# Four stage boundaries of a four-layer attention and expert kernel: queries copied inside SBUF, keys loaded ahead, a dense expert block with resident weights, later waits for stores

**Trace summary.** How to read it: one execution, slowest core, us unless ns; L and a number is a source line. 1 busy time by engine, 2 the same in 40 slices (tenths; PEclk the granted TensorE clock), 3 DMA queues, 4 the chain that set the end, 5 groups by cost and what they waited for, 6 DMA issues and landing times. The chain is left out here.

```text
span 1675.4 us, 30429 instructions
## 1 busy us (share of the span) xinstructions
PE 1389.0 (83%) x10166; PEld 743.0 (44%) x10166; DVE 1072.0 (64%) x3273; ACT 779.2 (47%) x1105; POOL 640.2 (38%) x433
## 2 busy tenths in 40 slices
PE   5999956549999999996238899996899669999982
PEld 3444345426666666664103333332666413333331
DVE  4878733266666666654957677763555687777735
ACT  3777721336666656652104455554233315555550
POOL 4666514316667666675422112201400342233000
PEclk9999967859999999997557999998799759999995
DMA  4666624435334323300063334300100133212000
GB/s 148 212 219 219 240 86 122 126 120 202 145 140 151 126 63 134 133 1 7 15 142 81 71 67 111 81 3 3 31 20 20 32 76 67 41 37 54 20 2 28
DMA packets 85514, 150.68 MB, mean 90 GB/s; under 512 B 18011, under 2 KB 57078, under 8 KB 81789
## 3 DMA queue, kind: packets, MB, share of 16 engines
q1 hardware_dynamic: 82262, 120.87, 25.3%
q10 hardware_dynamic: 1824, 25.17, 3.8%
q0 software_dynamic: 1296, 2.89, 0.6%
HBM read 99.95 MB, written 48.26 MB: 88 GB/s over the span
## 5 line engine op out<-in xcount | busy, mean ns | idle before, releaser
L1841 DVE CUSTOM_DVE_ANT_0 a_junk<-a_psM,a_madd 128x512 bf16<-128x512 f32 x512 | 332.1, 683 | 100.0 <-issue 97.2
L1787 ACT ACTIVATE a_probs<-a_psE 128x1024 f32<-128x1024 f32 x256 | 262.2, 1024 | 225.5 <-PE a_psE L1678 224.5
L2242 DVE TENSOR_REDUCE a_mx<-a_psM 128x1 f32<-128x512 f32 x236 | 148.2, 669 | 124.6 <-PE a_psM L2067 124.6
L1678 PE MATMUL a_psE<-a_maddT,res_identb 64*128 64x512 bf16 x1024 | 221.5, 388 | 2.1
L1655 PE MATMUL a_psM<-narrow_k_op,narrow_q_op 57*128 57x512 bf16 (+1 forms) x512 | 152.9, 415 | 58.8 <-DMA narrow_q_op<-a_qs 36.5
L190 POOL TENSOR_SCALAR res_xn<-res_X,res_mv,n_rstd 128x128 f32<-128x128 f32 x32 | 27.1, 854 | 402.3 <-DVE n_rstd L176 402.3
L2204 ACT ACTIVATE a_probs<-a_psE 128x1024 f32<-128x1024 f32 x128 | 130.9, 1025 | 85.2 <-PE a_psE L2089 81.8
L1689 PE MATMUL a_psO<-a_probs,narrow_values 128*32 128x256 f32 x2048 | 163.7, 393 | 2.7 <-ACT a_probs L1787 1.1
L2037 POOL TENSOR_TENSOR a_half_sum<-a_probs 128x1024 f32<-128x1024 f32 x64 | 150.9, 2357 | 33.1 <-ACT a_probs L2204 32.8
L2085 PE MATMUL a_psE<-a_qT,a_kT 64*128 64x256 f32 x1024 | 133.4, 380 | 0.0
L2101 PE MATMUL a_psO<-a_probs,a_values 128*64 128x256 f32 x1024 | 124.6, 385 | 0.8 <-ACT a_o_raw L2188 0.8
(11 more groups left out here) (333 smaller groups left out, 2541.3 us busy)
## 6 DMA issues: line engine op xcount, KB each, us to landing
wide_k<-a0a_k_stage SPq DMA_DIRECT2D x32, 512.0 KB, 3.1
wide_v<-a0a_v_stage SPq DMA_DIRECT2D x32, 512.0 KB, 4.3
a_k_part<-wide_k SPq DMA_DIRECT2D x64, 256.0 KB, 3.5
a_kT<-wide_k ACTq DMA_DIRECT2D x6, 2048.0 KB, 8.5
a_values<-wide_v ACTq DMA_DIRECT2D x6, 2048.0 KB, 8.8
keys<-a0a_parts SPq DMA_DIRECT2D x96, 64.0 KB, 2.0
narrow_k_op<-keys SPq DMA_DIRECT2D x32, 192.0 KB
f0e_w<-in_L_W SPq DMA_DIRECT2D x16, 256.0 KB
```

The source lines that it names most:

```text
L1678: return pe.matmul(psE[s % 2][:, j, :, :], res.identb[group, :], maddT[r][group, s % 2 * 2:s % 2 * 2 + 2, :], start=False, stop=last, skip ...
L1787: act.activation(probs[:, head:head + 2, k:k + 2, :], psE[s % 2][:], ACT.Exp).then_inc(exped, 1)
L1841: dve.tensor_tensor_reduce(junk[j][:], psM[j][:], madd[r][:, t, :], 1.0, -3.0e38, ALU.add, ALU.max, mx[r][:, max_place(h, t):max_place(h, ...
L2242: dve.tensor_reduce(mx[r][:, at:at + 1], max_bank(2 * p + t, j, first), AX.X, ALU.max).then_inc(max_read, 1)
```

**Starting point.**

| what | value |
| --- | --- |
| time, median of 3 runs | 1673.1 us (1671.96 to 1673.65) |
| the profiled execution | 1677.28 us, span 1675.4 us |
| TensorE matmul / weight load busy | 1389.0 us (83%) / 743.0 us (44%) |
| VectorE / ScalarE / GpSimd busy | 1072.0 / 779.2 / 640.2 us |
| mean granted TensorE clock | 0.89 |
| first attention block: last ScalarE copy begins / last stores issued / next block's first matmul | 207.58 / 211.47 / 215.72 us |
| layer 2 attention: query matmuls begin / first chunk's parts cut / first score matmul | 839.75 / 843.85 / 866.00 us |
| layer 2 experts: norm's last copy ends / SyncE's first load / combine weights done / last mean and variance done | 1169.70 / 1170.17 / 1201.84 / 1321.07 us |
| layer 3 attention: query matmuls begin / first chunk's parts cut / first score matmul | 1330.40 / 1336.67 / 1350.32 us |

**Computes.**

```python
x = x + tanh(g_xattn[0]) * L0_attention(layernorm(x), ctx)       # 64 heads of width 2
x = x + tanh(g_ffn[0])   * L0_experts(layernorm(x))              # queued, 8 experts
x = x + tanh(g_xattn[1]) * L1_attention(layernorm(x), ctx)       # 16 heads of width 64
x = x + tanh(g_ffn[1])   * L1_int8(layernorm(x))
x = x + tanh(g_xattn[2]) * L2_attention(layernorm(x), ctx)       # 16 heads of width 8, slopes, mask
# layer 2 experts: one shared and 15 routed ones, the best 3 of a softmax
probs = softmax(xt @ router_W + router_b); top_p, top_i = top_k(probs, 3)
h  = relu(einsum('nd,edh->neh', xt, eW1) + eb1)
ye = einsum('neh,ehd->ned', h, eW2) + eb2
x = x + tanh(g_ffn[2]) * (shared(xt) + einsum('ned,ne->nd', ye, cw))
x = x + tanh(g_xattn[3]) * L3_attention(layernorm(x), ctx)       # 16 heads of width 8, masked
x = x + tanh(g_ffn[3])   * L3_ternary(layernorm(x))
```

**Change tried.** In the first attention the waits for the stores of keys and values move from the end of its block to SyncE's program in the next block, and the staging tiles live that long. In both narrow attentions the DRAM tensor of query parts is gone: twelve copies for each batch go from the parts in SBUF to the operand tile in SBUF. The keys of batch 0 are loaded in the stage before, on SyncE for layer 2 and on GpSimd's queue for layer 3. The prologue's memsets are cut into pieces, with those for the keys first, and SyncE's loop over the batches is unrolled. The layer 2 experts have all weights resident, loaded in four groups during the normalization before them, which also holds the router's matmuls between its transposes. TensorE runs three experts of hidden values ahead; the routing precedes every addition, GpSimd waits for it before it makes the masks, and the output bias is added beside expert 7.

```diff
@@ attend_layer0, project_out: stores of keys and values @@
+    k_stage = [outer.sb(f"k_stage{i}", [P, 2, S2]) for i in range(4)]
+    v_stage = [outer.sb(f"v_stage{i}", [P, WIDE_V]) for i in range(KT)]
+    parts = [outer.sb(f"parts{i}", [P, 3, CHUNK], BF16) for i in range(2)]
...
+        res.stores = [(s, 96) for s in k_stored] + [(s, 16) for s in wk_stored + wv_stored]
...
-                for l in range(2):
-                    sp.wait_ge(k_stored[l], 96 * n_chunks)
-                for g in range(W_PAIRS // 2):
-                    sp.wait_ge(wk_stored[g], 16 * n_chunks)
-                for k in range(KT):
-                    sp.wait_ge(wv_stored[k], 16 * n_chunks)
...
             sp.wait_ge(zeroed, 1)
             sp.dma_start(bo[0:1, :], io[bo_name].unsqueeze(0)).then_inc(w_in, 16)
+            for sem, count in res.stores:
+                sp.wait_ge(sem, count * (B * S2 // CHUNK))
             constants.sync(sp, io, constants_in)
@@ experts (removed, printed above), Router.tensor (removed) @@
...
@@ new router and new layer2_experts @@
+L2_EXPERTS, L2_LOADS = 16, 4
+class DenseRouter(SharedRouter):
+    def __init__(self, ph, io, res, combine):
+        super().__init__(ph, io, res, combine)
+        E = L2_EXPERTS
+        self.w1, self.w2 = ph.sb("w1", [P, E, D]), ph.sb("w2", [P, E, D])
+        self.b1, self.b2 = ph.sb("b1", [P, E]), ph.sb("b2", [E, D])
+        self.weights_in = [ph.sem(f"weights_in{g}") for g in range(L2_LOADS)]
+    def sync(self, sp):
+        super().sync(sp)
+        io, n = self.io, L2_EXPERTS // L2_LOADS
+        sp.dma_start(self.b1[:], io["L2_b1"]).then_inc(self.weights_in[0], 16)
+        sp.dma_start(self.b2[:], io["L2_b2"]).then_inc(self.weights_in[0], 16)
+        for g in range(L2_LOADS):
+            some = slice(n * g, n * g + n)
+            sp.dma_start(self.w1[:, some, :], io["L2_W1"][some].rearrange("e d h -> d e h")).then_inc(self.weights_in[g], 16)
+            sp.dma_start(self.w2[:, some, :], io["L2_W2"][some].rearrange("e h d -> h e d")).then_inc(self.weights_in[g], 16)
 def layer2_experts(nc, io, res):
-    E = 16
+    E = L2_EXPERTS
+    LEAD, H_RING, B2_TURN = 3, 3, 6
     with Phase(nc, "f2") as outer:
         combine = outer.sb("combine", [P, E, NTILE])
-        experts(nc, io, res, "f2e", E, D, ACT.Relu, (io["L2_W1"], io["L2_W2"]), io["L2_b1"], io["L2_b2"], combine,
-                router=lambda ph: SharedRouter(ph, io, res, combine),
-                beside=lambda ph: MaskConstants(ph, res.narrow, io))
+        router = DenseRouter(outer, io, res, combine)
+        norm_phase(nc, io, res, "n5", router=router)
+        with Phase(nc, "f2e") as ph:
+            ahead = MaskConstants(ph, res.narrow, io, res.keys[LayerThree.keys])
+            w1, w2, b1, b2, weights_in = router.w1, router.w2, router.b1, router.b2, router.weights_in
+            stats_done, aggr_done = ph.sem("stats_done"), ph.sem("aggr_done")
+            hT = [ph.sb(f"hT{i}", [P, NTILE * P]) for i in range(LEAD + 1)]
+            cT = ph.sb("cT", [E, NTILE, P])
+            psH = [ph.ps(f"psH{i}", [P, CHUNK]) for i in range(H_RING)]
+            psY = [ph.ps(f"psY{i}", [P, 4, D]) for i in range(2)]
+            psB = ph.ps("psB", [P, 4, D])
+            hidden, acted, made, added = (ph.sem(n) for n in ("hidden", "acted", "made", "added"))
+            c_turned, c_copied, b2_made, b2_added = (ph.sem(n) for n in ("c_turned", "c_copied", "b2_made", "b2_added"))
+            with ph.block() as block:
+                @block.tensor
+                def _(pe):
+                    def hide(e, c):
+                        n = e * NCHUNK + c
+                        if n >= H_RING:
+                            pe.wait_ge(acted, n - H_RING + 1)
+                        if c == 0 and e % (E // L2_LOADS) == 0:
+                            pe.wait_ge(weights_in[e * L2_LOADS // E], 64 if e == 0 else 32)
+                        pe.matmul(psH[n % H_RING][:], w1[:, e, :], res.xnT[:, c * CHUNK:(c + 1) * CHUNK], start=True, stop=True).then_inc(hidden, 1)
+                    def give(e, c):
+                        m = e * NCHUNK + c
+                        pe.wait_ge(acted, m + 1)
+                        if m >= 2:
+                            pe.wait_ge(added, m - 1)
+                        for t in range(4):
+                            last = pe.matmul(psY[m % 2][:, t, :], hT[e % (LEAD + 1)][:, (4 * c + t) * P:(4 * c + t + 1) * P], w2[:, e, :],
+                                             start=True, stop=True)
+                        last.then_inc(made, 1)
+                    def turn_combine(c):
+                        pe.wait_ge(router.step, 3)
+                        if c >= 1:
+                            pe.wait_ge(c_copied, c)
+                        for t in range(4):
+                            last = pe.transpose(psB[0:E, t, :], combine[:, :, 4 * c + t], res.ident[:])
+                        last.then_inc(c_turned, 1)
+                    def output_bias(c):
+                        pe.wait_ge(c_copied, NCHUNK)
+                        if c >= 1:
+                            pe.wait_ge(b2_added, c)
+                        for t in range(4):
+                            last = pe.matmul(psB[:, t, :], cT[:, 4 * c + t, :], b2[:], start=True, stop=True)
+                        last.then_inc(b2_made, 1)
+                    for e in range(LEAD):
+                        for c in range(NCHUNK):
+                            hide(e, c)
+                    for e in range(E):
+                        for c in range(NCHUNK):
+                            give(e, c)
+                            if e + LEAD < E:
+                                hide(e + LEAD, c)
+                            if e == B2_TURN:
+                                turn_combine(c)
+                            if e == B2_TURN + 1:
+                                output_bias(c)
+                @block.scalar
+                def _(act):
+                    def hide(e):
+                        if e == 0:
+                            act.wait_ge(weights_in[0], 64)
+                        for c in range(NCHUNK):
+                            n = e * NCHUNK + c
+                            if e > LEAD:
+                                act.wait_ge(made, (e - LEAD - 1) * NCHUNK + c + 1)
+                            act.wait_ge(hidden, n + 1)
+                            act.activation(hT[e % (LEAD + 1)][:, c * CHUNK:(c + 1) * CHUNK], psH[n % H_RING][:], ACT.Relu, bias=b1[:, e:e + 1]).then_inc(acted, 1)
+                            if e == B2_TURN + LEAD:
+                                act.wait_ge(c_turned, c + 1)
+                                act.copy(cT[:, 4 * c:4 * c + 4, :], psB[0:E]).then_inc(c_copied, 1)
+                    router.scalar(act)
+                    for e in range(E):
+                        hide(e)
+                @block.vector
+                def _(dve):
+                    router.shared(dve)
+                    router.vector(dve)
+                    for e in range(E):
+                        for c in range(NCHUNK):
+                            m = e * NCHUNK + c
+                            dve.wait_ge(made, m + 1)
+                            for k in range(4):
+                                t = 4 * c + k
+                                last = dve.scalar_tensor_tensor(res.X[:, t, :], psY[m % 2][:, k, :], combine[:, e, t:t + 1],
+                                                                res.X[:, t, :], ALU.mult, ALU.add)
+                            last.then_inc(added, 1)
+                            if e == B2_TURN + 1:
+                                dve.wait_ge(b2_made, c + 1)
+                                dve.wait_ge(added, m + 1)
+                                x = res.X[:, 4 * c:4 * c + 4, :]
+                                dve.tensor_tensor(x, psB[:], x, ALU.add).then_inc(b2_added, 1)
+                            if e == E - 1:
+                                dve.wait_ge(added, m + 1)
+                                tile_stats(dve, res, 4 * c, 4, 4 * c, stats_done, aggr_done)
+                    dve.wait_ge(aggr_done, NTILE)
+                @block.gpsimd
+                def _(pool):
+                    pool.wait_ge(router.step, 3)
+                    ahead.gpsimd(pool)
@@ NarrowBuffers, NarrowConstants (in layer1_int8), MaskConstants @@
+    def load_keys(self, sp, ks, u, r, sem):
+        one = bass.ds(u, 1)
+        for j in range(2):
+            for first, end in RUNS:
+                rows_j = slice(j * GROUP_ROWS + first * HEAD_E, j * GROUP_ROWS + end * HEAD_E)
+                sp.dma_start(self.k_op[r][rows_j].rearrange("p t k -> p (t k)"),
+                             ks[one, j, 0:end - first].rearrange("o c e t k -> (o c e) (t k)")).then_inc(sem, 16)
+    def load_positions(self, sp, u, r, sem):
+        for j, a in ((j, a) for j in range(2) for a in range(3)):
+            at = j * GROUP_ROWS + HEAD_ROWS + 3 * a
```

(148 more changed lines are left out.)

**Predicted.** Each of four stage boundaries was taken to be worth what its own last wait costs: 12.5 + 5.8 + 14.5 + 2.5 = 35.3 us less, so 1638 us. The range was 1622 to 1654 us.

**Outcome.** The kernel now needs 2.9% less time.

The changed kernel takes 1622.32 us (median of 4 runs, 1621.67 to 1622.71) against 1672.53 us (1667.85 to 1673.65). The ratio is 0.9714, 95% interval 0.9695 to 0.9732, so 50.2 us less where 35.3 us were forecast. The profiled execution has a span of 1620.9 us.

What follows compares the result with a forecast made beforehand.

Steps and rivals of the forecast that it cites:

- The narrow prologues: Start of both narrow attentions: first score near 853.5 instead of 866.0 (12.5 us less) and 1344.5 instead of 1350.3 (5.8 us).
- the issue of twelve copies: Narrow attentions, before the first score: 5 to 6 us to issue the query copies, then 2 to 3 us of landing.
- The rounds of the layer 2 attention: Layer 2 attention after its first score: no gain in the sum, which priced only the wait before that score.
- The warning of a slower kernel: SyncE, 14 later batches: small copies delay the maxima by 3 us each, eating 42 us, giving 1680 us; chance of slower 0.03.
- The layer 2 experts: Layer 2 expert stage: sixteen experts at 7.1 us, bias work inside, stage ends near 1306.5 instead of 1321.1, 14.5 us less.
- the seam: Between layer 2 experts: 0.9 us each, a wait for fresh hidden values that three experts of lead take away.
- The stores: After the first attention's block: 3 us at most regained from the idle, weights queue behind, so 2.5 us.

**Why the direction was right and the size was too small.**

**The main cause.** There are two traces of each kernel, and each stage is measured from its normalization's first operation to the next one's. Of the 50 us, 24.3 us (first pair of traces) to 29.4 us (second pair) come from the layer 2 attention, 14.0 to 14.4 us from its experts, 7.0 us from the int8 stage and 3.0 to 4.2 us from the layer 3 attention. With nothing but the queries copied inside SBUF and SyncE's loop unrolled, the kernel before already takes 1647.54 us against 1668.82 us: 21.3 us of the gain.

**The narrow prologues (forecast 12.5 and 5.8 us): right in layer 2, a third too much in layer 3.** The first score matmul came 12.0 and 3.9 us earlier within its stage. The mis-sized term was the issue of twelve copies, taken as 5 to 6 us: it measured 8.29 and 7.88 us. In layer 2 the keys loaded ahead, to which the forecast gave no term, made up for it: with keys and positions back in the prologue the first score came 7.2 us later, in layer 3 no later. So that the 12.5 us came out in layer 2 is in part luck.

**The rounds of the layer 2 attention (forecast nothing): the step that failed.** The rounds are what follows the first score matmul, up to the next normalization. The forecast's sum held only the first wait of the stage, and took the later batches as unchanged. They became 12.3 us shorter in the first pair of traces and 17.7 us in the second. Unrolling SyncE's loop alone took 7.5 to 10.5 us out of them (5.9 us in the timed runs), and the copies in place of the reads from DRAM another 8.7 us. The trace before had a row for the larger part: TensorE waited 12.4 us, in six places, for the maxima's copies, which stand behind the batch's loads (14.9 us in the second trace); after the change it waited 1.8 and 1.1 us. The warning of a slower kernel (twelve small copies delay the maxima, 1680 us) had found the right queue and the wrong sign. With the copies the wait fell by 9.1 us, though a batch's copies took 8.3 to 9.5 us to issue and its six transfers from DRAM 3.8 us unrolled; why is open. What the loop cost is not settled either: unrolled, it cut these waits by 2.3 us of the 7.5. The rest goes along with the granted TensorE clock, which was 0.50 in the first 34 us of the rounds before and 0.55 with the loop unrolled, and 0.92 and 0.94 over the first 270 us; which of the two drove the other was not separated.

**The int8 stage (forecast nothing): a step that was left out.** The forecast gave the sliced memsets no term. In the trace before, single operations of VectorE on 128 elements a row took up to 3.50 us, each ending with a memset of GpSimd:

```profile
805.52 3.58 POOL L1396 MEMSET narrow_k_op<- 128x4096 bf16 x1
805.68 3.50 DVE L2334 TENSOR_SCALAR q_wr<-q_wr 128x128 f32<-128x128 f32 x1
```

With the memsets whole again in the changed kernel the stage took 45.54 us instead of 38.69 us. The Trainium skill says of this, in "SBUF — State Buffer", section "Who interferes with whom", that VectorE's two-port modes, which tensor_scalar can enter, and GpSimd exclude each other for a whole instruction, and that the later one is blocked. The trace agrees: 3.48 us beside memsets of 3.5 us, 0.51 us beside pieces of 0.58 us.

**The layer 2 experts (forecast 14.5 us): the size was right, measured 14.0 and 14.4 us, but the seam was misread.** The norm grew as said: from its first operation to the experts' block 8.6 us before (1161.62 to 1170.17) and 14.4 us after (1124.95 to 1139.37), 5.9 us where about 6 were forecast. The routing took 9.4 us (1139.57 to 1148.99), beside 12.97 us of hidden matmuls, and neither TensorE nor VectorE's additions waited on it. From the first hidden matmul to the next norm the changed stage took 131.7 us, where 129 were forecast. The 7.93 us for an expert before was read at the end of the routing's disturbance; in the steady rounds an expert took 7.35 us. The rows are the first outputs of experts 0 and 2, and then the first additions of two later experts, one behind the other (1290.89 to 1298.24):

```profile
1183.98 1.05 PE L752 MATMUL f2e_psY<-f2e_w,f2e_hT 128*128 128x128 f32 x8
...
1208.77 1.16 PE L752 MATMUL f2e_psY<-f2e_w,f2e_hT 128*128 128x128 f32 x8
...
1290.89 1.13 DVE L812 SCALAR_TENSOR_TENSOR res_X<-f2e_psY,f_combine,res_X 128x128 f32<-128x128 f32 x4 [1.67 <-PE f2e_psY L752]
...
1298.24 1.13 DVE L812 SCALAR_TENSOR_TENSOR res_X<-f2e_psY,f_combine,res_X 128x128 f32<-128x128 f32 x4 [1.67 <-PE f2e_psY L752]
```

After the change it takes 7.0 us, so the seam was 0.35 us and not 0.9 us. Most of the gain came from elsewhere. Before, the outputs of experts 0 and 1 took 24.8 us (1183.98 to 1208.77), as VectorE did the routing between their additions; after, 14.0 us. The part behind the last expert's outputs fell from 11.9 to 5.3 us, as the output bias no longer stands there, and the first hidden matmul came 4.6 us earlier. The outputs of the other fourteen experts took only 1.5 us less, with the bias work now among them. Against these, twelve hidden chunks ahead put the first output 9.5 us further behind the first hidden matmul. The busy share did not show the seam: TensorE shows 100.00 us busy in the 100 us from 1210 us on, with 550 matmul records, and 97.00 us in the 97 us from 1153 us on after the change, with 563. That it was the lead and not the resident weights that closed the seam was not tried alone, nor was the order of routing and additions, nor GpSimd's wait for the routing.

**The stores (forecast 2.5 us): nothing measurable.** With the waits for the stores moved into the next block, that block's first matmul came at 213.43 instead of 215.72 us, but its bias had landed only at 217.19 us, and the first projection matmul began at 218.09 instead of 218.64 us. Up to the next norm, four traces with the waits at the old place show 229.8 to 233.0 us and four with late waits 230.9 to 232.2 us. The wait for the stores was turned into one for the loads issued after them.

**The sum.** 12.5 + 5.8 + 14.5 + 2.5 = 35.3 us were forecast; the missing 15 us are the rounds (12.3 us) and the int8 stage (7.0 us), less the stores (2.5 us) and the issue of the copies in layer 3 (1.9 us). The measured 1622.32 us lies at the very edge of the range, 1622 to 1654 us.

**What to carry to other kernels.**

When a load path is changed inside a loop over batches, price every batch and not only the first: small urgent transfers that the same engine issues behind the loads show up as a wait with a low total and a high count, and they move with it. Where a small VectorE operation takes several times its usual duration, look at what GpSimd runs beside it; cutting that instruction into pieces cost nothing here, as GpSimd was off the path. Read a round's length in its steady part, over several rounds, and not beside a disturbance. A wait that is moved past a block's end is worth only what the loads queued behind the stores allow.

**What the runs showed of the hardware that was not expected.**

- A memset of GpSimd held a tensor_scalar of VectorE up to its end: 3.48 us for an operation on 128 elements a row that took 0.51 us beside pieces. The tensor_reduce beside the same memsets was not held up: 2.29 us with whole ones and with pieces. The pieces still cost VectorE something: 0.71 us for a tensor_scalar on 512 elements a row, which took 0.43 us behind the memsets. The pieces cost GpSimd 13.84 us instead of 10.53 us for the same bytes, off the path.
- Twelve copies of 32 KB inside SBUF took SyncE 8.29 us to issue, 0.69 us each (8.29 / 12), and the last had landed 1.9 us later (841.69 - 839.84). The six transfers from DRAM of the kernel before took 3.98 us to issue, 0.66 us each, but stood behind their own store.
- An issuing loop with a register for the batch cost 7.5 to 10.5 us in traces, and 5.9 us in the timed runs, against the same transfers unrolled, in the layer 2 attention, and nothing in the layer 3 attention, which loads no masks and positions (316.8 and 315.6 us against 317.1 us). The loads of one batch took SyncE 10.9 to 11.7 us to issue from the loop and 9.5 to 10.9 us unrolled.
- One stage alone, the layer 0 experts, took 108.4 us in one trace of the kernel before and 102.8 to 103.7 us in seven others, one of them of the same kernel.
